# A graph attention kernel on one core: one order of work for every turn, with the transposes moved ahead of attention and a new plan of PSUM banks

### Which function is being tuned?

```python
def _layernorm(x, axis=-1, eps=1e-05):
    m = jnp.mean(x, axis=axis, keepdims=True)
    v = jnp.var(x, axis=axis, keepdims=True)
    return (x - m) / jnp.sqrt(v + eps)
...
    def _L0_gnn_ref(x, a, kernel):
        t = jnp.einsum('bnm,bmf->bnf', a, x)
        out = jnp.einsum('bnf,fd->bnd', t, kernel)
        out = jax.nn.relu(out)
        mask = (jnp.sum((x != 0).astype(jnp.float32), axis=-1, keepdims=True) > 0).astype(jnp.float32)
        return out * mask

    def _L1_gnn_ref(x, adj, Wq_w, Wq_b, Wk_w, Wk_b, Wv_w, Wv_b):
        query = jnp.einsum('bnd,od->bno', x, Wq_w) + Wq_b
        keyt = jnp.einsum('bnd,od->bno', x, Wk_w) + Wk_b
        value = jnp.einsum('bnd,od->bno', x, Wv_w) + Wv_b
        weight = jnp.einsum('bqd,bkd->bqk', query, keyt)
        weight = adj * jnp.exp(weight)
        weight = weight / jnp.sum(weight, axis=2, keepdims=True)
        return jnp.einsum('bqk,bkd->bqd', weight, value)
    x = _layernorm(x + _L0_gnn_ref(x, adj, L0_gnn_kernel), axis=-1)
    x = _layernorm(x + _L1_gnn_ref(x, adj, ...), axis=-1)
```

### What was edited?

TensorE gets turn 14's order in every turn: Y, O of the next graph, V, S, X1T of the next graph, A key by key, and then T whole. The banks are dealt anew: Y and S begin in 4 and 5, V takes 6, 7, 0, 1, T takes 6 and 7, A takes 0, 1, 4, 5, and the waits follow. Y now waits for all of the attention output `u` of the graph before, and the third block of S waits for the first half of `v_l` and for `c_key`. VectorE does `add_input` and `normalise_first` of graph m+1 before the weights of graph m in every turn but the first ones, with `find_shift` and the products of the weights behind them. ScalarE's `scale_x1` goes between its first exponentials, and its `x1t_h` ahead of `normalise`. GpSimd's `find_first_deviation` goes ahead of `find_deviation`, `split_x` and the last `split_adj`. The operations, their shapes and their number stay.

```diff
@@ -91,15 +91,15 @@
 
         psum = ctx.enter_context(nc.psum_tensor("psum", [P, 8, BANK], f32))
         Y_BANK = [4, 5]
-        V_BANK = [6, 7, 2, 3]
-        S_BANK = [4, 5, 0, 1]
         O_BANK = [2, 3]
-        Q_BANK = [4, 5, 6, 7]
+        V_BANK = [6, 7, 0, 1]
+        S_BANK = [4, 5, 6, 7]
         X1T_BANK = [2, 3]
-        T_BANK = [0, 1]
+        Q_BANK = [0, 1, 4, 5]
+        T_BANK = [6, 7]
         FOLD_BANK = [4, 5]
-        BIAS_BANK = 6
-        WARM_BANK = 7
+        BIAS_BANK = 0
+        WARM_BANK = 1
 
         x_in = [sem("x_in0"), sem("x_in1")]
         x0_in = [sem(f"x0_in{k}") for k in range(BLOCKS)]
...
@@ -263,19 +258,15 @@
             def make_y(m):
                 def add_high(fo, c):
                     for w in (wqk_h, wqk_l):
-                        nc.tensor.matmul(psum[:, y_bank(m)[fo], :], w[:, c, fo * P:(fo + 1) * P], x1t_h[:, c, :],
+                        nc.tensor.matmul(psum[:, Y_BANK[fo], :], w[:, c, fo * P:(fo + 1) * P], x1t_h[:, c, :],
                                          start=(c == 0 and w is wqk_h), stop=False)
 
                 def add_low(fo, c):
-                    return nc.tensor.matmul(psum[:, y_bank(m)[fo], :], wqk_h[:, c, fo * P:(fo + 1) * P], x1t_l[:, c, :],
+                    return nc.tensor.matmul(psum[:, Y_BANK[fo], :], wqk_h[:, c, fo * P:(fo + 1) * P], x1t_l[:, c, :],
                                             start=False, stop=(c == CHUNKS - 1))
 
-                if is_last(m):
-
-                    reach(pe, exp_out, m - 1, 4, 4)
-                else:
-
-                    reach(pe, u_out, m - 1, 4, 2)
+
+                reach(pe, u_out, m - 1, 4, 4)
                 for c in range(CHUNKS):
                     reach(pe, x1th_out, m, 2, c + 1)
                     add_high(0, c)
...
@@ -291,12 +282,10 @@
 
             def make_v(m):
 
-                reach(pe, u_out, m - 1, 4, 4)
+                if exists(m + 1):
+                    reach(pe, tl_out, m + 1, 2, 2)
                 for k in range(BLOCKS):
                     rows = slice(k * P, (k + 1) * P)
-                    if k == 2 and is_last(m + 1):
-
-                        reach(pe, r_out, m + 1, 2, 2)
                     for n, (st, mv, c) in enumerate(low_last(x1t_h, x1t_l, wv_h, wv_l)):
                         last = nc.tensor.matmul(psum[:, V_BANK[k], 0:VCOLS], st[:, c, rows], mv[:, c, 0:VCOLS],
                                                 start=(n == 0), stop=(n == 3 * CHUNKS - 1))
...
@@ -307,9 +296,10 @@
                 reach(pe, yh_out, m, 2, 2)
                 reach(pe, yl_out, m, 2, 2)
                 for k in range(BLOCKS):
-                    if k == 2 and exists(m + 1):
-
-                        reach(pe, tl_out, m + 1, 2, 2)
+                    if k == 2:
+
+                        reach(pe, vl_out, m, 2, 1)
+                        reach(pe, c_out, m, 1, 1)
                     rows = slice(k * P, (k + 1) * P)
                     for n, (st, mv, c) in enumerate(low_last(y_h, y_l, x1t_h, x1t_l)):
                         last = nc.tensor.matmul(psum[:, S_BANK[k], :], st[:, c, rows], mv[:, c, :],
...
@@ -357,12 +347,8 @@
                 for f in range(CHUNKS):
                     reach(pe, th_out, m, 2, f + 1)
                     reach(pe, tl_out, m, 2, f + 1)
-                if is_last(m):
-
-                    reach(pe, x1tl_out, m - 1, 2, 2)
-                else:
-
-                    reach(pe, vl_out, m - 1, 2, 2)
+
+                reach(pe, x1tl_out, m - 1, 2, 2)
                 for half in range(2):
                     for k in range(2):
                         rows = slice((2 * half + k) * P, (2 * half + k + 1) * P)
...
@@ -424,43 +408,34 @@
                         pe.wait_ge(bias_out, 1)
                         pe.wait_ge(wvh_out, 1)
                         pe.wait_ge(wvl_out, 1)
-                    if is_last(m + 1):
-                        make_o(m + 1)
-                    make_v(m)
-                    make_scores(m)
-                if exists(m + 1) and not is_last(m + 1):
+                if exists(m + 1):
                     if is_first(m + 1):
 
                         fold_weights()
                         pe.wait_ge(w0h_out, 1)
                         pe.wait_ge(w0l_out, 1)
                     make_o(m + 1)
-                if is_last(m + 1):
-                    make_x1t(m + 1, 0)
-                    make_x1t(m + 1, 1)
-                if is_last(m) or is_last(m + 1):
+                if exists(m):
+                    make_v(m)
+                    make_scores(m)
+                    if exists(m + 1):
+                        make_x1t(m + 1, 0)
+                        make_x1t(m + 1, 1)
                     make_attention(m, range(BLOCKS), (0, 1))
                     make_attention(m, (0, 1), (2, 3))
                     make_attention(m, (2,), (2, 3))
                     make_attention(m, (3,), (2, 3))
-                elif exists(m):
-                    for q in range(BLOCKS):
-                        make_attention(m, (q,))
                 if is_first(m + 2):
                     make_first_t()
                 elif exists(m + 2):
                     make_t(m + 2, 0)
+                    make_t(m + 2, 1)
                 if is_first(m + 1):
-                    make_t(m + 2, 1)
                     pe.wait_ge(id_in, 16)
                     make_x1t(m + 1, 0)
                     make_x1t(m + 1, 1)
 
                     fold_biases()
-                elif exists(m + 1) and exists(m + 2):
-                    make_x1t(m + 1, 0)
-                    make_x1t(m + 1, 1)
-                    make_t(m + 2, 1)
 
             each_turn(turn)
...
@@ -559,25 +534,26 @@
                         reach(act, s_mm, m, 4, k + 1)
                         nc.scalar.activation(wgt[:, k, :], psum[:, S_BANK[k], :], ACT.Exp,
                                              bias=c_key[:, k:k + 1]).then_inc(exp_out, 1)
-                        if is_last(m + 1) and k < 2:
+                        if after and k < 2:
                             scale_x1(m + 1, k)
                         if k:
                             split_weights(k - 1)
                     split_weights(BLOCKS - 1)
                     if later:
                         split_adj(m + 2, 3)
-                if exists(m - 1) and not is_last(m - 1):
-                    normalise(m - 1, 0)
-                    normalise(m - 1, 1)
-                if after and later:
+                if is_first(m + 1):
                     scale_x1(m + 1, 0)
                     scale_x1(m + 1, 1)
-                if later:
                     split_t(m + 2, 0)
                 if after:
                     for c in range(CHUNKS):
                         reach(act, x1t_mm, m + 1, 2, c + 1)
                         nc.scalar.activation(x1t_h[:, c, :], psum[:, X1T_BANK[c], :], ACT.Copy).then_inc(x1th_out, 1)
+                if exists(m - 1) and not is_last(m - 1):
+                    normalise(m - 1, 0)
+                    normalise(m - 1, 1)
+                if later and not is_first(m + 1):
+                    split_t(m + 2, 0)
                 if later and not is_first(m + 2):
                     sum_x(m + 2)
                 if is_last(m):
...
@@ -713,9 +689,9 @@
                         sum_statistics(m - 1, (2 * fo, 2 * fo + 1))
                     if now:
                         reach(dve, yh_out, m, 2, fo + 1)
-                        nc.vector.scalar_tensor_tensor(y_l[:, fo, :], psum[:, y_bank(m)[fo], :], y_bias[:, fo:fo + 1],
+                        nc.vector.scalar_tensor_tensor(y_l[:, fo, :], psum[:, Y_BANK[fo], :], y_bias[:, fo:fo + 1],
                                                        as32(y_h[:, fo, :]), ALU.add, ALU.subtract).then_inc(yl_out, 1)
-                if is_last(m + 1):
+                if now and after:
                     add_input(m + 1)
                 if finish:
                     find_variances(m - 1, (0, 1))
...
@@ -750,10 +726,10 @@
                         if k:
                             split_weights(k - 1)
                     split_weights(BLOCKS - 1)
-                if after and later:
+                if is_first(m + 1):
                     add_input(m + 1)
                     normalise_first(m + 1)
-                if is_last(m + 1):
+                elif after:
                     split_x1t(m + 1)
                 if is_last(m):
                     dve.wait_ge(norm_out, 2 * GRAPHS - 3)
...
@@ -773,10 +749,9 @@
                     dve.wait_ge(wvch_out, 1)
                     nc.vector.tensor_tensor(wv_l[:, :, FEATURES], psum[:, FOLD_BANK[0]:FOLD_BANK[0] + 2, FEATURES],
                                             as32(wv_h[:, :, FEATURES]), ALU.subtract).then_inc(wvc_out, 1)
+                    split_x1t(m + 1)
                 elif later:
                     split_t(m + 2, 0)
-                if after and later:
-                    split_x1t(m + 1)
                 if is_first(m + 1):
```

(7 more changed lines are left out.)

### Where does the old version spend its time?

The page is one execution under the profiler, slowest core; times in us unless marked ns, Lnnn a source line. Parts: engine busy times, 40 slices in busy tenths (PEclk is TensorE's granted clock), DMA queues, the critical chain, the costliest instruction groups (busy, mean ns, idle before and its releaser), DMA issues.

```text
span 435.8 us, 7502 instructions
## 1 busy us (share of the span) xinstructions
PE 426.2 (98%) x2669; PEld 385.3 (88%) x2669; DVE 346.2 (79%) x919; ACT 280.0 (64%) x565; POOL 192.9 (44%) x159
## 2 busy tenths in 40 slices
PE   7999999999999999999999999999999999999993
PEld 7889899898998989899898988989899898988993
DVE  3778698796968869698796969879698796969785
ACT  5585575767757586675767757586675767743662
POOL 3163364625536263454625436363454625432031
PEclk9999999999999999999999999999999999999998
DMA  7713106023060410406023060411505033010102
GB/s 244 273 50 99 48 2 184 11 67 127 2 193 2 119 76 32 162 0 193 3 68 127 0 195 2 143 52 48 147 0 194 0 76 119 2 50 0 51 0 96
DMA packets 15732, 35.47 MB, mean 81 GB/s; under 512 B 1744, under 2 KB 3024, under 8 KB 15696
## 3 DMA queue, kind: packets, MB, share of 16 engines
q1 hardware_dynamic: 15120, 34.48, 24.5%
q10 hardware_dynamic: 576, 0.52, 0.4%
HBM read 26.61 MB, written 8.39 MB: 80 GB/s over the span
## 4 chain that ended last, share of the span: by engine, by line
PE 95%; DVE 1%; DMA 1%; issue 1%; ACT 0%; DVEq 0%; POOLq 0%; POOL 0%; SPq 0%
PE psum L386 21%; PE psum L322 20%; PE psum L315 20%; PE psum L301 10%; PE psum L370 10%; PE psum L266 7%; PE psum L400 3%; PE psum L270 3%; DMA adj<-in_adj_t 1%; PE psum L247 0%; DVE y_l L716 0%; DVE r L644 0%; DVE stats L621 0%; DVE u L615 0%; PE psum L256 0%
## 5 line engine op out<-in xcount | busy, mean ns | idle before, releaser
L807 POOL TENSOR_TENSOR adj_l<-adj,adj_h 128x512 fp32r<-128x512 f32 x56 | 72.1, 1299 | 117.6 <-ACT adj_h L481 117.6
L386 PE MATMUL psum<-v_h,wgt_h 128*128 128x258 f32 x256 | 72.4, 283 | 0.0
L386 PE MATMUL psum<-v_l,wgt_h 128*128 128x258 f32 x256 | 72.3, 282 | 0.0
L386 PE MATMUL psum<-v_h,wgt_l 128*128 128x258 f32 x256 | 72.2, 282 | 0.0
L837 POOL TENSOR_TENSOR x1b<-x,bv 128x1024 f32<-128x1024 f32 x16 | 38.2, 2386 | 52.4 <-DVE u L615 51.2
L602 DVE TENSOR_TENSOR t_l<-psum,t_h 128x512 fp32r<-128x512 f32 x32 | 22.0, 690 | 46.9 <-ACT t_h L485 46.9
L560 ACT ACTIVATE wgt<-psum,c_key 128x512 f32<-128x512 f32 x64 | 43.7, 683 | 23.5 <-PE psum L315 23.3
L322 PE MATMUL psum<-adj_h,x_h 128*128 128x512 f32 x128 | 51.2, 400 | 0.1
L554 ACT ACTIVATE wgt_h<-wgt 128x512 fp32r<-128x512 f32 x64 | 40.2, 627 | 16.3 <-DVE wgt L748 16.3
L322 PE MATMUL psum<-adj_h,x_l 128*128 128x512 f32 x128 | 50.1, 391 | 0.0
L315 PE MATMUL psum<-x1t_l,y_h 128*128 128x512 f32 x128 | 50.0, 391 | 0.0
(11 more groups left out here) (89 smaller groups left out, 1132.3 us busy)
## 6 DMA issues: line engine op xcount, KB each, us to landing
adj<-in_adj_t SPq DMA_DIRECT2D x64, 256.0 KB, 5.3
xin<-in_x SPq DMA_DIRECT2D x15, 512.0 KB, 6.0
out<-yout SPq DMA_DIRECT2D x15, 512.0 KB, 2.9
xin<-in_x ACTq DMA_DIRECT2D x4, 128.0 KB, 5.9
wq_f<-in_wq_bq SPq DMA_DIRECT2D x1, 258.0 KB, 5.2
w_f<-in_w SPq DMA_DIRECT2D x1, 256.0 KB, 3.9
wk_f<-in_wk SPq DMA_DIRECT2D x1, 256.0 KB, 4.1
wv_f<-in_wv_t SPq DMA_DIRECT2D x1, 256.0 KB, 5.8
```

The source lines that it names most:

```text
L386: last = nc.tensor.matmul(psum[:, Q_BANK[q], 0:VCOLS], st[:, k, q * P:(q + 1) * P], mv[:, k, :], start=(k == 0 and n == 0), stop=(k == BLO ...
L807: nc.gpsimd.tensor_tensor(adj_l[:, k, :], adj[:, m % RING, k, :], as32(adj_h[:, k, :]), ALU.subtract).then_inc(adjl_out, 1)
```

### How fast was the old version?

| what | value |
|---|---|
| time, median of 3 runs (lowest to highest) | 437.18 us (437.11 to 437.46) |
| the profiled execution's own time | 437.73 us |
| its span | 435.8 us |
| TensorE busy (matmuls) | 426.2 us, 98% |
| VectorE busy | 346.2 us, 79% |
| ScalarE busy | 280.0 us, 64% |
| GpSimd busy | 192.9 us, 44% |
| chain of work that ended last | TensorE 95%, VectorE 1%, DMA 1% |
| idle of TensorE's matmuls put down to a wait | 2.2 us, all before the first product |
| wait of TensorE's weight loads for `r` at line 301 | 0.4 us, once |

### What did the forecast say?

The prediction took TensorE to bound the kernel, if the other engines deliver in time. It added 14 x 1.5 = 21 us of waits before A, less 0.4 us, to 437.2 us: 457.8 us, range 444 to 463 us.

### What happened to the run time?

The kernel now needs 5.0% more time.

The changed kernel takes 458.94 us at the median of 5 runs (458.75 to 460.58), against 437.44 us for the kernel before, timed again beside it. The ratio is 1.0498, with a 95% interval of 1.0484 to 1.0513: slower by 21.5 us. The profiled execution took 460.58 us with a span of 458.8 us, 23.0 us over the span before.

The account below looks back on a forecast made before the run.

Parts of the forecast that it names:

- TensorE bounds the kernel and its own work stays the same: Whole kernel: TensorE is 98% busy and 95% of the chain, and the change takes none of its work away.
- The last turn but one shows the margin of the new order without x_l: Turn 14: the first wgt_l ended 1.14 us before A began; without the 0.4 us wait about 0.7 us remains.
- the case that x_l does no harm: No standstill, or VectorE passes ahead of x_l: turn 14's margins hold in all turns, time 436.7 us.
- x_l will run where VectorE wants SBUF and hold it back 2.2 to 2.3 us: Behind rstd, x_l holds up the first normalisation's shift and delays the weights 2.2 to 2.3 us, before the first wgt_l.
- Attention then waits about 1.5 us a turn: Before A: the weights' delay of 2.2 to 2.3 us, less the 0.7 us margin, leaves a wait of about 1.5 us.
- This in 14 turns, 0 to 13: A's wait of about 1.5 us comes in each of turns 0 to 13, 21 us in all.
- Nothing else is lost, and 0.4 us is won in turn 14: Beside A's waits, only turn 14's 0.4 us wait for r goes, through the new banks; X1T costs about the same.
- My own rule: Read from turn 6 of the kernel before: VectorE's operation on two SBUF tiles stands still for GpSimd's x_l.

### Why was the prediction right, and what it missed?

The main cause of the measured outcome, 437.4 to 458.9 us, is that one small operation of VectorE, the shift of the first normalisation, now falls together with GpSimd's subtraction x_l and stands still until that ends: 2.24 us instead of 0.16 us, in turns 1 to 13, in front of the weights that TensorE needs next. That is 19.5 us by the intervals from attention to attention. With nothing changed but x_l held back behind the last low part of the weights, the interval from attention to attention fell from 27.55 to 26.03 us and the time to 440.4 us. The second cause is a wait of 1.84 us in the last turn, from its new banks; with other banks there as well the time was 436.8 us.

- **TensorE bounds the kernel and its own work stays the same.** Right. With x_l held back and the last turn's banks changed, the new order ran without a wait behind the first products, in 436.8 us.
- **The last turn but one shows the margin of the new order without x_l: 1.14 us as measured, 0.7 us without the wait for r.** Right. With x_l held back the first low part ended 0.72 us before attention began in the turn looked at, and attention waited for nothing in any turn. The forecast for the case that x_l does no harm, given as 436.7 us, is 437.2 less 0.4, so 436.8 us.
- **x_l will run where VectorE wants SBUF and hold it back 2.2 to 2.3 us.** Right in its place, a little too large in size: 2.24 us less the shift's own 0.16 us is 2.08 us. x_l was forecast behind the reciprocal deviations, which is where it ran: from 200.59 to 203.00 in the turn looked at, with the shift from 200.77 to 203.01. Halving x_l (2.41 to 1.29 us) shortened the shift to 1.13 us and the kernel to 444.5 us.
- **Attention then waits about 1.5 us a turn.** Right: 19.55 us over 13 intervals is 1.50 us. The margin was a little too large as well and made up for the 0.2 us above: attention begins 0.15 us behind the end of the low part (206.05 and 206.20), so of the 0.72 us 0.57 us can be used, and 2.08 less 0.57 is 1.51 us. Only 1.05 us of it shows as idle time of the matmuls (0.89 us before attention and 0.16 us in the transposes), so the interval has to be measured, not the wait alone.
- **This in 14 turns, 0 to 13.** Wrong by one. In turn 0 there is no earlier graph to finish. GpSimd began x_l 0.89 us ahead of VectorE's first operation on two SBUF tiles (35.19 and 36.08), so that one was held until x_l ended and took 1.52 us, and VectorE had less to do in that turn. Attention began at 40.90 us, about where it would have without (40.13 us before, and 0.87 us of transposes now ahead of it); only its own row grew, to 6.01 us from 5.76 us. That is about 1.3 us too much in the sum.
- **Nothing else is lost, and 0.4 us is won in turn 14.** The gain was there: with x_l held back the interval to turn 14's attention was 26.03 us in place of 27.38 us, and of these 1.35 us the moved transposes are 0.87 us. That leaves 0.48 us. The missing term is the last turn. Its Y now writes banks that attention has just filled and waits for all of `u`; with no T between them TensorE stood 1.84 us. Other banks for that turn alone took 1.98 us off, from 458.94 to 456.96 us. The wait stood in the diff, in the line that lost its special case for the last graph, and the prediction passed over it.

The two misses partly cancel: 1.3 us too much, 2 us too little. So the forecast of 457.8 us against 458.9 us is closer than its parts. The mechanism was named and its big term holds; the sum was also lucky by some 1.3 us.

The Trainium skill, "SBUF — State Buffer", section "Who interferes with whom", says that VectorE shares one pair of SBUF ports with GpSimd, as an exclusive lock held for the whole instruction. By the same section, operations with two SBUF inputs need it while GpSimd reads SBUF, and so does `tensor_scalar` in a two-port mode, while those with at most one SBUF input outside these modes do not. The traces agree: the two-tile shift stood 2.24 us, a 128x256 `tensor_scalar` 2.25 us and a 128x2 one 1.35 us, each until about the end of x_l, and two subtractions of 128x512 from PSUM took their usual 1.29 us beside it. My own rule, read off the kernel before, had the first kind only, and it placed x_l badly in the first repair: moved ahead of the reciprocal deviations, x_l met the 128x2 `tensor_scalar` that writes the variance, and the time was 450.1 us instead of about 440. That the `tensor_scalar` operations were in a two-port mode is taken from the Trainium skill; no trace names the mode.

What stays open: the order without its two costs is 0.58 us faster than the kernel before (436.79 against 437.37 us), and 0.5 us of it lies in turn 14's interval, where the wait for r was; no run shows whether the small rest is real. Nor was it tried to give VectorE's order back and keep the rest.

### What carries over to other kernels?

When an order of work moves, look at what runs on GpSimd at the new place of every VectorE operation that reads SBUF only: an operation on one or two columns can cost as much as GpSimd's longest instruction. Its trace sign is a tiny operation with a long duration that ends with a GpSimd instruction; it counts as busy, so no list of waits shows it (VectorE was 346 us busy in the kernel before, where such a meeting cost no time, and 318 us busy once x_l was held back and met nothing, with the same work). Place the GpSimd instruction beside VectorE's reads of PSUM, and test each special case of the last turn that a tidier plan drops.

### What did the runs show of the hardware?

- A `tensor_scalar` on one SBUF tile isn't safe beside GpSimd's x_l: 128x2 took 1.35 us instead of 0.17 us (x_l moved ahead of the reciprocal deviations), 128x256 2.25 us instead of 0.41 us (the shift written as tile times scalar). In the second kernel a `tensor_scalar` on 128x1 ran in 0.21 us with x_l running. That the width makes the difference is inferred from these three; no run varied it alone.
- VectorE's statistics (0.75 us for two) and their aggregation (0.25 us) ran at their usual length beside x_l, with x_l moved ahead of the reciprocal deviations.
- A single standing still of TensorE of 1.84 us was followed by a lower granted clock in some executions and not in others. It stands before the last Y in five profiles. Over the 4 us behind it the clock was 0.66 in the changed kernel, 0.59 with x_l moved ahead of the reciprocal deviations and 0.57 with the shift as tile times scalar; it was 1.00 with half of x_l and with x_l held back. The interval between the last two attentions was 20.53 to 20.56 us in the first three and 18.98 to 19.00 us in the other two, against 16.80 us in the kernel before and 16.82 us with other banks. So the wait cost 2.2 us and the clock, where it fell, another 1.6 us.
- The spans of the nine executions with x_l held back fell into two groups, five at 436.9 to 437.3 us (the profiled one among them) and four at 438.6 to 438.9 us. The step is of the clock's size, but that the upper group is the low clock isn't shown: its executions weren't profiled, and the kernel before, which has no such wait, had three of eighteen spans at 436.9 to 437.2 us, at a mean clock of 0.996, and the others at 435.2 to 435.8 us, at 0.994 to 0.997. With the wait taken away as well, nine of ten spans lay between 434.7 and 435.2 us and one at 436.5 us.
- The thirteen waits of about 1.05 us a turn left the clock at 1.00.
